# A batch loop written out in full, and convolution taps, one 1x1 chunk and rectifications placed elsewhere in the batch

**Profile.** One profiled execution on the slowest core, in us unless ns is written; L12 is line 12 of the kernel. 1 busy time (PEld: TensorE's weight loads), 2 busy tenths in 40 slices (PEclk: granted clock), 3 DMA queues, 4 the chain that ended last, 5 costly groups with the idle time before them and its releaser, 6 DMA issues.

```text
span 3881.3 us, 52487 instructions
## 1 busy us (share of the span) xinstructions
PE 3209.3 (83%) x17184; PEld 2336.8 (60%) x17184; DVE 2676.3 (69%) x3305; ACT 2032.2 (52%) x3267; POOL 524.8 (14%) x264
## 2 busy tenths in 40 slices
PE   4487888979888798787888879798797988879878
PEld 3356565665756657566565655657566575665737
DVE  5668576785857858577695766857568585785843
ACT  4553746546464563645637456373554646556352
POOL 0002011120301203011020110202102020120302
PEclk8799999989999999999999999999898998989989
DMA  4255555555655555555555555555555555556556
GB/s 132 82 163 191 179 170 184 172 175 183 190 177 162 178 199 174 180 165 178 179 181 189 168 180 174 180 185 179 164 169 178 190 184 174 164 176 204 165 172 195
DMA packets 539461, 677.52 MB, mean 175 GB/s; under 512 B 46944, under 2 KB 440320, under 8 KB 539136
## 3 DMA queue, kind: packets, MB, share of 16 engines
q1 hardware_dynamic: 539136, 673.46, 54.7%
HBM read 404.90 MB, written 268.44 MB: 173 GB/s over the span
## 4 chain that ended last, share of the span: by engine, by line
issue 28%; PE 28%; DVE 24%; ACT 15%; DMA 4%; DVEq 1%; ACTq 0%; SPq 0%
PE pslot L518 20%; DVE xr L959 12%; DVE xs L1125 4%; DVE fxl L1111 3%; ACT staged L847 2%; PE pslot L600 2%; PE pslot L582 2%; ACT pix L827 2%; DMA cols<-rows_to_columns 2%; DMA rows_to_columns<-staged 2%; ACT xr L756 2%; DVE fxl L946 1%; ACT half_sq L850 1%; ACT half_sq L881 1%; PE pslot L713 1%
## 5 line engine op out<-in xcount | busy, mean ns | idle before, releaser
L959 DVE SCALAR_TENSOR_TENSOR xr<-padded,dw_sb,xr 128x1024 f32<-128x1024 f32 x1024 | 1370.2, 1393 | 2.3
L503 POOL TENSOR_TENSOR xs<-xs,turned 128x512 f32<-128x512 f32 (+1 forms) x256 | 523.5, 2051 | 3347.9 <-ACT turned L821 3297.7
L946 DVE TENSOR_TENSOR fxl<-xs,fxh 128x1024 fp32r<-128x1024 f32 x256 | 308.1, 1222 | 426.7 <-ACT fxh L736 426.5
L518 PE MATMUL pslot<-fxh,pwh 128*128 128x512 f32 x1024 | 427.8, 418 | 76.1 <-DVE fxl L1111 54.5
L518 PE MATMUL pslot<-fxh,wrh 128*128 128x512 f32 x1024 | 419.9, 410 | 49.8 <-DVE fxl L946 49.8
L820 ACT ACTIVATE turned<-pslot 128x504 f32<-128x504 f32 (+1 forms) x256 | 146.9, 576 | 597.0 <-PE pslot L518 595.4
L736 ACT ACTIVATE fxh<-xs 128x1024 fp32r<-128x1024 f32 x256 | 269.5, 1061 | 348.6 <-PE pslot L518 347.6
L518 PE MATMUL pslot<-eh,wah 128*128 128x256 f32 (+1 forms) x1152 | 340.1, 295 | 125.0 <-DVE xs L1125 88.0
L1125 DVE SCALAR_TENSOR_TENSOR xs<-pslot,po_b,xs 128x512 f32<-128x512 f32 x512 | 359.0, 741 | 109.1 <-PE pslot L518 107.1
L518 PE MATMUL pslot<-fxl,pwh 128*128 128x512 f32 x1024 | 416.2, 406 | 0.0
L518 PE MATMUL pslot<-fxh,pwl 128*128 128x512 f32 x1024 | 414.8, 405 | 0.0
(11 more groups left out here) (105 smaller groups left out, 5233.2 us busy)
## 6 DMA issues: line engine op xcount, KB each, us to landing
xs<-in_x SPq DMA_DIRECT2D x128, 1024.0 KB, 5.6
xs<-in_x SPq DMA_DIRECT2D x480, 256.0 KB, 3.7
out_y<-xs SPq DMA_DIRECT2D x480, 256.0 KB, 2.7
rows_to_columns<-staged SPq DMA_DIRECT2D x256, 256.0 KB, 3.5
cols<-rows_to_columns SPq DMA_DIRECT2D x128, 512.0 KB, 4.4
columns_to_rows<-staged SPq DMA_DIRECT2D x128, 512.0 KB, 3.2
pix<-columns_to_rows SPq DMA_DIRECT2D x128, 512.0 KB, 4.7
xs<-in_x SPq DMA_DIRECT2D x32, 192.0 KB, 4.5
```

The lines of the kernel that those rows point to most:

```text
L503: nc.gpsimd.tensor_tensor(own, own, turned[:, half, :, 0:S * n], ALU.add).then_inc(even_in[half][i % 2], 1)
L518: mm = nc.tensor.matmul(dst, w[a], v[c], start=first and n == 0, stop=last and n == 2, skip_group_check=True)
L946: nc.vector.tensor_tensor(fxl[:, tiles, :], xs[:, k % 2, tiles, :], fxh[:, tiles, :].bitcast(F32), ALU.subtract).then_inc(x_low, 1)
L959: nc.vector.scalar_tensor_tensor(out=conv_out(t, j), in0=conv_view(t, j, tap), scalar=dw_sb[:, t, tap:tap + 1], in1=conv_out(t, j), op0=AL ...
```

**Starting point.**

- time, median of 3 runs: 3880.22 us (3869.5 to 3899.56)
- the profiled execution's own time: 3883.53 us
- its span in the profile: 3881.3 us
- TensorE matmul (PE) busy: 3209.3 us, 83%
- VectorE (DVE) busy: 2676.3 us, 69%
- ScalarE (ACT) busy: 2032.2 us, 52%
- GpSimd (POOL) busy: 524.8 us, 14%
- data DMA queue, share of 16 engines: 54.7%
- instruction fetch, two queues: 2.80 MB and 1.26 MB
- granted TensorE clock, mean: 0.933

**Computes.**

```python
xr = jnp.einsum('bchw,oc->bohw', x, reduce_w) + reduce_b[:, None, None]      # 512 -> 256 channels
xr = lax.conv_general_dilated(xr, dw_w, (1, 1), 'SAME', feature_group_count=MID, ...)  # depthwise 3x3
xr = xr + dw_b[:, None, None]
xr = (xr - bn_mean[:, None, None]) * inv[:, None, None] + bn_beta[:, None, None]
xr = jax.nn.relu(xr)
fft_feat = jnp.fft.fft2(xr, norm='ortho')
qkv = fft_feat.reshape(Bsz, HEADS, MID // HEADS, HWn)
qn = qkv / jnp.maximum(nrm, NORM_EPS)
attn = jax.nn.softmax((jnp.einsum('bhcn,bhdn->bhcd', qn, qn) * temperature).real, axis=-1)
out = jnp.einsum('bhcd,bhdn->bhcn', attn, qkv.real)
out = jnp.fft.ifft2(out.reshape(Bsz, MID, Hh, Ww), norm='ortho').real
g = jax.nn.sigmoid(jax.nn.relu(jnp.mean(xr, axis=(-2, -1)) @ gate_w1.T + gate_b1) @ gate_w2.T + gate_b2)
fwm = jnp.fft.ifft2(fft_feat * jnp.fft.fft2(g[:, :, None, None] * xr)).real
y = jnp.einsum('bchw,oc->bohw', jnp.concatenate([out, fwm], axis=1), post_w) + post_b[:, None, None] + x
```

**Patch.** The hardware loops of SyncE, GpSimd, TensorE, ScalarE and VectorE become Python loops, so that every batch's instructions stand in the program. A0 moves from the end of the row stage to the unit group g = 6 of it, A1 takes its old place, A2 to A4 follow D2 0 to 2, and A5 follows D2 4. Of the 64 taps 28 instead of 22 lie ahead of the post stage: 20 instead of 12 behind D2 units, from D2 1 on, and 8 instead of 10 behind A6 and A7; most post chunks have 5 taps instead of 6. Rectifications of the next image are at least three half chunks apart, and the squares of one channel tile follow one half chunk behind, those of the other two. The loads of x are issued at other places to suit, and a `nop` ahead of each row transform is gone.

```diff
@@ -24,8 +24,8 @@
 CONV_ROWS = 16
 NCONV = S // CONV_ROWS
 CONV_OPS = len(TAPS) * 2
-CONV_EARLY = {("D2", 2): 2, ("D2", 3): 4, ("D2", 4): 4, ("D2", 5): 1, ("D2", 6): 1, ("A", 6): 5, ("A", 7): 5}
-CONV_PER_POST = [1, 2] + [1, 5] * 6 + [3, 0]
+CONV_EARLY = {("D2", 1): 4, ("D2", 2): 2, ("D2", 3): 3, ("D2", 4): 5, ("D2", 5): 2, ("D2", 6): 2, ("D2", 7): 2, ("A", 6): 5, ("A", 7): 3}
+CONV_PER_POST = [1, 3] + [1, 4] * 6 + [2, 0]
 PSLOTS = 3
 NST = 4
 SLOT_FREE = ("G", "G2", "E0", "E1")
@@ -122,8 +122,10 @@
             order.append(("G", g - 3))
         if g >= 1:
             order.append(("D1", g - 1))
+        if g == 6:
+            reduce_next(0)
     order += [("G", 5), ("D1", 7), ("G", 6)]
-    reduce_next(0)
+    reduce_next(1)
     order += [("G", 7), ("CS", 0)]
     for g in range(7):
         order.append(("D2", g))
@@ -131,8 +133,8 @@
             order.append(("G2", 0))
         if g >= 1:
             order.append(("D3", g - 1))
-        if g < 5:
-            reduce_next(g + 1)
+        if g in (0, 1, 2, 4):
+            reduce_next({0: 2, 1: 3, 2: 4, 4: 5}[g])
         if g == 6:
             order.append(("W", 0))
     order += [("D2", 7), ("D3", 6), ("D3", 7)]
@@ -433,19 +435,19 @@
                         residual(k)
                 for g in range(NG):
                     write_rows(g, b, last)
-                    if g == 3:
-                        next_x(2)
+                    if g in (3, 7):
+                        next_x(2 if g == 3 else 3)
                 wait_written(32 * NG // NST, b)
                 read_tiles(cols, columns, 0, cols_full)
                 read_tiles(cols, columns, 1, cols_full)
-                next_x(3)
+                next_x(4)
                 for g in range(NG):
                     if g >= 1:
                         write_columns(g - 1, b, last)
                     if g + 2 < NG:
                         wait_filled(sp, ("D2", g), b, last)
                         read_tiles(cols, columns, g + 2, cols_full)
-                    if 4 <= g + 4 < NCH:
+                    if 1 <= g < 4:
                         next_x(g + 4)
                 write_columns(NG - 1, b, last)
                 wait_written(WR_PER, b)
@@ -479,7 +481,7 @@
             for k in range(2):
                 wait_x_split(NCH - 2 + k, 0)
                 load_x(1, k)
-            with sp.Fori(0, B - 2) as b:
+            for b in range(B - 2):
                 batch(b, False, True)
 
             batch(B - 2, False, False)
@@ -503,7 +505,7 @@
                         nc.gpsimd.tensor_tensor(own, own, turned[:, half, :, 0:S * n],
                                                 ALU.add).then_inc(even_in[half][i % 2], 1)
 
-            with pool.Fori(0, B) as b:
+            for b in range(B):
                 batch(b)
 
 
@@ -555,7 +557,6 @@
 
                     i = u[1]
                     k = begin(u, ("T1", i))
-                    pe.nop(nofuse=True)
                     for h in range(2):
                         for a in range(2):
                             own = slice(S * a, S * (a + 1))
@@ -716,7 +717,7 @@
                     else:
                         post_conv(i, int(kind[1]))
 
-            with pe.Fori(0, B - 1) as b:
+            for b in range(B - 1):
                 batch(b, False)
             batch(B - 1, True)
 
@@ -756,10 +757,10 @@
                     nc.scalar.activation(conv_out(t, j), conv_out(t, j), ACT.Relu, scale=bn_s[:, t:t + 1],
                                          bias=bn_b[:, t:t + 1], accum_out=sums[:, t, j:j + 1]).then_inc(relu_done, 1)
 
-            def squares(j, base):
+            def squares(j, base, tiles=range(CT)):
 
                 act.wait_ge(relu_done, CT * (j + 1) + base)
-                for t in range(CT):
+                for t in tiles:
                     for half in range(2):
                         n = 2 * (CT * j + t) + half
                         if not (isinstance(base, int) and base + n == 0):
@@ -794,8 +795,11 @@
                 done_relu = NCONV * CT * (b + 1)
 
 
-                relu_at = [next(p for p in range(2 * NCH) if conv_before(p) >= CONV_OPS * (j + 1))
-                           for j in range(NCONV)]
+                relu_at = []
+                for j in range(NCONV):
+                    ready = next(p for p in range(2 * NCH) if conv_before(p) >= CONV_OPS * (j + 1))
+                    relu_at.append(max(ready, relu_at[-1] + 3 if relu_at else 2))
+                squares_at = [(min(p + 1 + t, 2 * NCH - 1), j, t) for j, p in enumerate(relu_at) for t in range(CT)]
 
                 def next_full(k):
 
@@ -913,9 +917,11 @@
                         for j in range(NCONV):
                             if not last and p == relu_at[j]:
                                 relu(j, done_taps)
-                                squares(j, done_relu)
-
-            with act.Fori(0, B - 1) as b:
+                        for at, j, t in squares_at:
+                            if not last and p == at:
+                                squares(j, done_relu, [t])
+
+            for b in range(B - 1):
                 batch(b, False)
             batch(B - 1, True)
 
@@ -1134,7 +1140,7 @@
                 assert count[0] == SMALL_PER, count
                 assert last or early[0] == sum(CONV_EARLY.values())
 
-            with dve.Fori(0, B - 1) as b:
+            for b in range(B - 1):
                 batch(b, False)
             batch(B - 1, True)
```

**Outcome.** Change in run time: -4.1%.

The kernel after took 3718.64 us (median of 4 runs, 3711.89 to 3728.24) beside 3875.43 us for the kernel before: ratio 0.9586, 95% interval 0.9536 to 0.9636, 157 us less. In a second comparison it took 3720.10 us beside 3886.47 us, ratio 0.9574 (0.9531 to 0.9617). The kernel before differs from chip to chip and from run to run (3859.6 to 3906.7 us over all comparisons), so each ratio is taken against its own runs beside it.

What follows compares the result with a forecast made beforehand. Bounds by stage: VectorE in post, both VectorE and TensorE nearly full in late column slices, ScalarE in row. 3880 - 68 (loop head) - 90 (taps) + 30 (column taps, chunk) = 3752 us; predicted 3750, range 3680 to 3825.

Steps and rivals of the forecast that it cites:

- The loop's head: At batch boundaries: ScalarE's 3.32 us standstill and 1.28 us table load, 14 times, disappear with the loops; 68 us taken off.
- The taps: Post stage: 8 fewer taps of 1.2 to 1.6 us in VectorE's queue; TensorE's room limits gain to 6 us, 90 over 15 batches.
- Taps in the column stage and the moved chunk: Column stage gains 8 taps, its 6 us chunk moves to the row stage; 2 us a batch charged, 30 us.
- Rectifications and squares "move little": At the batch boundary: relu waits and squares behind them change little, as last taps and squares stay last; no separate gain.
- The sum: Whole kernel: 3880 - 68 - 90 + 30 = 3752 us.
- The way to the other side: Row stage takes 6 us, column stage gives nothing back, post gain capped at 4: 3992 us; slower by over 1% 0.05.

**Why the prediction was right, and which of its steps were not.**

The main cause of the 157 us is in two halves. With only the five hardware loops written out the kernel took 93 us less (3776.59 against 3869.72 us); with only the new placement and the loops kept it took 67 us less (3803.17 us). In the second half it is the eight taps moved out of the post stage, with the chunk moved early enough to make room for them: with the taps alone put back the post stage went from 104.5 to 110.8 us a batch (3823.42 us in all), and with the chunks put back, and four taps that depend on them one unit later, the column stage went from 76.2 to 85.9 us (3772.88 us).

- **The loop's head, forecast 68 us.** The forecast took the idle time and the table load ahead of ScalarE's first copy of each batch, 3.32 and 1.28 us, as lost. That was right in kind: they are gone, the copy now starts while the last square's sum is being read out, and ScalarE executes 32 table loads instead of 48. It was too small. The loops alone gave 93 us. TensorE's waits for the first row transforms fell by 79.5 us (84.7 us before, 5.2 us with the loops written out), and the row stages grew shorter by 80 us. The forecast's own lines gave 75 us, 57.1 of idle time and 14 loads of 1.28, and it gave no reason for taking 68; the boundary that it showed, 4.6 us, is also shorter than the mean of the 14, 5.4 us. What the other 13 of the 93 us are stays open. The Trainium skill, page "Runtime: NRT & Kernel Launch", section "Instruction fetch mechanics", says that a taken branch to a page of instructions that is not at hand forces a fetch before execution goes on. The trace agrees in so far as the idle time stood 14 times at the loop's head, not where the loop is first entered nor behind it, and vanished with the loop. That the time went into a fetch, it doesn't show.
- **The taps, forecast 6 us a batch.** The size was right: the kernel after with its taps put back has a post stage 6.3 us longer. The reason was not. The forecast took 10 us off VectorE and let TensorE's lack of room cut the gain to 6. But VectorE itself worked only 6.7 us less in the stage (91.81 against 98.55 us), and the stage followed it; that the two numbers meet is luck. The taps that stay are slower: in the post stage one took 1.53 us in the mean, against 1.42 us with the taps put back, because GpSimd's adds held up more of them (159 of the run's 1024 took over 1.35 us, against 105), as the last section shows. In the slices VectorE is still full (10.00 and 9.53 us in 10) and TensorE has 9.3 to 9.5 instead of 7.59; over the whole stage VectorE is busy 88% before and after, and TensorE 85% instead of 80%. The line of taps in the forecast's rows shows 1.22 us a tap; the 1.6 us of its range does not stand there.
- **Taps in the column stage and the moved chunk, charged 2 us together.** This step missed. With the taps put back, the row stage takes 7.0 us more than with only the loops written out (46.0 against 39.0) and the column stage 3.1 us less, so the moved chunk costs 3.9 us net. The eight added taps then cost nothing: without them the column stage was 76.1 us, with them 76.2 us. The prediction charged them for VectorE's full slices late in the stage; its idle time earlier in the stage decided, and the moved chunk is what lets taps into it.
- **Rectifications and squares "move little".** A small miss: putting them together again costs 1.2 us a batch in the post stage, where TensorE then waits 15 times, 23.0 us in all, for a copy late in ScalarE's queue.
- **The sum.** 3752 us forecast, 3718.64 us measured. The placement came out near its forecast (60 us against 67 us with the loops kept) partly by luck, as its parts missed in opposite directions: the chunk cost more than was charged, the added taps cost the column stage nothing, and the spread rectifications gave 1.2 us of post stage that it did not count. The difference is mostly the loops, 68 us against 93 us.
- **The way to the other side.** It needed a column stage that is held by the added taps while the row stage carries the chunk. The two did not come together: with the chunk moved the taps cost the column stage nothing, and with the chunks put back the column stage took 85.9 us instead of 79.3, but the row stage 39.0 instead of 46.0, and even that kernel took 3772.88 us, ratio 0.9704.

The chunk was 6 us of TensorE work in the forecast, but the row stage takes 7.0 us more and the column stage gives back 3.1. The traces show where some of this goes. TensorE's waits for the first column tiles, which end the row stage, rose:

```profile
PE pslot L578 <- DMA cols<-rows_to_columns: 55.2, 16, 4.7
```

That is 3.4 us a batch (55.2 / 16); with only the loops written out it was 24.2 us in all, 1.5 a batch. With the chunk moved, a 1 MB load of x is issued 3 us ahead of the two tile loads; with the old order it comes behind them. The tile loads' median time to landing went from 4.4 to 5.2 us. That the load of x is what delays them fits these rows but was not tried by itself. In the 10 us ahead of the column stage TensorE then has 6.59 us of work instead of 9.28 with only the loops written out, and in the 10 us behind it a granted clock of 0.83 instead of 1.00:

```profile
1993.90:2003.90 10.00, 6.59 (x35) 4.95 (x33) 2.88 (x3) 3.50 (x5) 0.00 (x0) 1.00 0.87 268
2003.90:2013.90 10.00, 9.96 (x42) 6.74 (x44) 3.00 (x5) 4.27 (x6) 0.00 (x0) 0.83 0.46 167
```

Over the whole column stages the mean granted clock is 0.95 instead of 0.98, and TensorE's busy time there fell by 3.1 us, not 6 (74.4 to 71.3 us, with only the loops written out against the kernel after). That fits a chunk whose gain the lower clock takes back in part, but it is argued from these rows, not tried.

**What to carry to other kernels.**

An idle "issue" time and a table load at a loop's first instruction, when a busy engine waits for that instruction, are worth the unrolling: here 5 us of 237 a batch, and the program fetched fewer bytes than the loop. When taking work off a full engine, ask not how much idle time the other stage has but where in it the work's input is ready: moving a chunk made a hole usable. Beside the kernel with only its loops written out (230.0 us a batch), the moved chunk without the added taps was 2.9 us a batch longer, the added taps without the moved chunk 0.4 us shorter in the profiles (1.6 us by the two ratios, 0.9704 and 0.9767, which come from different chips), and both together 3.4 us shorter; all three have the rectifications spread, which is worth 1.0 us of the last figure. So two moves that each look neutral or worse have to be tried together before either is dropped.

**What the runs showed of the hardware.**

VectorE's taps and GpSimd's adds slow each other. VectorE's and GpSimd's timelines in the post stage of the kernel after:

```profile
2134.57 6.92 DVE L965 SCALAR_TENSOR_TENSOR xr<-padded,dw_sb,xr 128x1024 f32<-128x1024 f32 x4
...
2146.55 4.86 DVE L965 SCALAR_TENSOR_TENSOR xr<-padded,dw_sb,xr 128x1024 f32<-128x1024 f32 x4
```

```profile
2134.72 2.25 POOL L505 TENSOR_TENSOR xs<-xs,turned 128x512 f32<-128x512 f32 x1 [7.51 <-ACT turned L825]
2137.26 1.93 POOL L505 TENSOR_TENSOR xs<-xs,turned 128x512 f32<-128x512 f32 x1 [0.29 <-DMA xs<-in_x]
2148.59 5.23 POOL L505 TENSOR_TENSOR xs<-xs,turned 128x512 f32<-128x512 f32 x2 [9.39 <-ACT turned L825]
```

Four taps took 6.92 us beside two GpSimd adds of 2.25 and 1.93 us; one by one they took 1.27, 2.29, 2.31 and 1.27 us, and the first add ended 1.13 us after the first tap did. Further on four taps took 4.86 us, as fast as in the column stage, where GpSimd is idle (4.88 us), and it is an add that is slow: 3.98 us, beside 1.29 us for the next. Over the whole run a tap took 1264 to 2398 ns, and its mean rose from 1393 to 1429 ns while that of an add fell from 2051 to 1869 ns. The Trainium skill, page "SBUF — State Buffer", section "SBUF: two separate sides", says that a VectorE operation with two SBUF inputs and a GpSimd operation that reads SBUF exclude each other on a shared port, and that the first to start holds it. The trace agrees: taps and adds take turns in the first stretch, and in the second the add that starts while a tap runs ends 1.16 us after the last tap of the row.
